# Self-attention: maxima six steps ahead of the exponentials instead of seven, and each quad's turn to rows two steps ahead instead of three

## The edit

LEAD becomes 6. The turn of a quad's maxima stands at the end of the step two before the quad's first shifted score, in place of three before. What hung on the old distance (the wait for the second batch, the zeroing of the value bank, the list of slots for the three banks) moves by one step, and so do the logits of the first batch on TensorE; on ScalarE their exponential moves from the head of step 27 to its middle.

```diff
-    LEAD = 7
+    LEAD = 6
...
-        for step in range(-3, GROUPS):
+        for step in range(-2, GROUPS):
...
-            if step % 4 == 1 and (step + 3) // 4 < B * QUADS:
-                SLOTS_E.append(("max", (step + 3) // 4))
+            if step % 4 == 2 and (step + 2) // 4 < B * QUADS:
+                SLOTS_E.append(("max", (step + 2) // 4))
...
-            SIDE = {22: "norm", 27: "logits", 29: "probs"}
+            SIDE = {22: "norm", 29: "probs"}
...
+                    elif step == 27:
+                        gate(0, "logits")
                     exponential(4 * step + 2)
                     exponential(4 * step + 3)
-                if step % 4 == 1 and (step + 3) // 4 < B * QUADS:
-                    max_rows((step + 3) // 4)
+                if step % 4 == 2 and (step + 2) // 4 < B * QUADS:
+                    max_rows((step + 2) // 4)
...
-                if step == -3:
+                if step == -2:
                     pe.wait_ge(v_ev, B)
                     pe.wait_ge(qk_ev, 2)
...
-                if step >= -3 and step % 4 == 1 and (step + 3) // 4 < B * QUADS:
-                    max_turn((step + 3) // 4)
-                if step == 25:
+                if step >= -2 and step % 4 == 2 and (step + 2) // 4 < B * QUADS:
+                    max_turn((step + 2) // 4)
+                if step == 26:
                     gate(0, "logits")
...
-                if step_ == -4:
+                if step_ == -3:
                     add_v(1)
                     dve.wait_ge(qk_ev, 2)
                     dve.memset(ps[:, 6, :], 0.0).then_inc(pv_zero, 1)
```

## The computation

```python
x = jnp.transpose(xt + conv_b[None, :, None], (0, 2, 1))
qkv = x @ wqkv.T + bqkv
q, k, v = jnp.split(qkv, 3, axis=-1)
...
scores = jnp.einsum('bhqd,bhkd->bhqk', q, k) / jnp.sqrt(jnp.float32(dh))
attn = jax.nn.softmax(scores, axis=-1)
ctx = jnp.einsum('bhqk,bhkd->bhqd', attn, v)
```

## Baseline

| | |
|---|---|
| time, median of 3 | 475.69 us (474.49 to 476.12) |
| profiled execution | 479.45 us, its span 477.6 us |
| TensorE busy (PE) | 399.9 us, 84% |
| VectorE busy (DVE) | 301.0 us, 63% |
| ScalarE busy (ACT) | 249.1 us, 52% |
| row maxima, line 1551, DVE | 64 of 1221 ns, from 228.6 us on |
| exponentials, line 728, ACT | 128 of 598 ns |
| shifted scores, line 1044, PE | 128 of 399 ns, 249.8 to 354.9 us |

### Profiler output for the unedited kernel

How to read it: one execution, slowest core, us unless ns; L and a number is a source line. 1 busy time by engine, 2 the same in 40 slices (tenths; PEclk the granted TensorE clock), 3 DMA queues, 4 the chain that set the end, 5 groups by cost and what they waited for, 6 DMA issues and landing times.

```text
span 477.6 us, 5568 instructions
## 1 busy us (share of the span) xinstructions
PE 399.9 (84%) x1932; PEld 217.5 (46%) x1932; DVE 301.0 (63%) x553; ACT 249.1 (52%) x493; POOL 85.4 (18%) x59
## 2 busy tenths in 40 slices
PE   3789999674588689784859999988999999999994
PEld 2657789432576367753311222232224444444441
DVE  4656985599958769634497888885124644373343
ACT  3664543788714546641217888867872435343340
POOL 7003343001004747700080000004000000000000
PEclk9999999995699869898656999999999999999998
DMA  7921300000000410007304400000021011101200
GB/s 245 247 68 44 133 0 1 1 0 1 0 1 1 139 38 0 3 16 194 54 21 145 101 2 1 3 1 1 2 68 45 0 44 42 47 24 44 60 7 22
DMA packets 24241, 22.31 MB, mean 47 GB/s; under 512 B 9183, under 2 KB 18917, under 8 KB 24213
## 3 DMA queue, kind: packets, MB, share of 16 engines
q1 hardware_dynamic: 23288, 20.94, 16.0%
q10 hardware_dynamic: 925, 1.02, 1.2%
HBM read 18.12 MB, written 3.70 MB: 46 GB/s over the span
## 4 chain that ended last, share of the span: by engine, by line
PE 61%; DVE 18%; ACT 7%; POOL 6%; issue 3%; DMA 3%; SPq 1%; POOLq 0%; ACTq 0%; DVEq 0%
PE ps L1156 12%; PE ps L1167 12%; PE ps L1056 6%; PE ps L967 4%; PE ps L1044 4%; PE ps L930 3%; PE ps L958 3%; DVE nm L1551 3%; POOL reg L473 3%; PE ps L1033 2%; ACT reg L728 2%; POOL reg L454 2%; PE ps L895 2%; PE ps L856 2%; PE ps L937 1%
## 5 line engine op out<-in xcount | busy, mean ns | idle before, releaser
L1551 DVE TENSOR_REDUCE nm<-ps 128x2 f32<-128x1024 f32 x64 | 76.1, 1221 | 19.9 <-PE ps L1033 19.4
L728 ACT ACTIVATE reg<-ps 128x512 f32<-128x512 f32 x128 | 68.6, 598 | 24.8 <-PE ps L1044 24.5
L772 ACT ACTIVATE reg<-ps,cols 128x512 f32<-128x512 f32 x64 | 43.7, 688 | 59.2 <-PE ps L1156 59.2
L1634 DVE TENSOR_TENSOR reg<-reg,ffnT 128x512 f32<-128x512 f32 x64 | 42.9, 691 | 49.5 <-ACT reg L772 35.2
L1156 PE MATMUL ps<-xT,wreg 128*128 128x512 f32 x128 | 61.7, 608 | 0.0
L1167 PE MATMUL ps<-reg,wreg 128*128 128x512 f32 x128 | 57.8, 594 | 0.0
L454 POOL TENSOR_TENSOR reg<-reg,sr 128x1232 f32<-128x1232 f32 x16 | 36.0, 2251 | 40.9 <-DVE sr L1341 32.0
L1044 PE MATMUL ps<-prep,Kst 50*128 50x512 bf16 x128 | 39.2, 399 | 4.4 <-ACT reg L728 4.0
L967 PE MATMUL ps<-vreg,reg 128*128 128x128 f32 x320 | 39.0, 279 | 0.0
L967 PEld LDWEIGHTS ps<-vreg,reg 128*128 128x128 f32 x320 | 37.8, 196 | 0.2 <-issue 0.2
L1167 PEld LDWEIGHTS ps<-reg,wreg 128*128 128x128 f32 x128 | 23.8, 190 | 29.3 <-issue 27.8
(11 more groups left out here) (197 smaller groups left out, 586.2 us busy)
## 6 DMA issues: line engine op xcount, KB each, us to landing
ffnT<-probs_d SPq DMA_DIRECT2D x16, 256.0 KB, 3.1
wreg<-in_L_ffn_w SPq DMA_DIRECT2D x1, 2048.0 KB, 8.9
qk_stacks<-reg SPq DMA_DIRECT2D x8, 192.0 KB, 2.9
prep<-qk_stacks SPq DMA_DIRECT2D x8, 192.0 KB, 4.6
wreg<-in_L_xattn_w_q SPq DMA_DIRECT2D x2, 512.0 KB, 7.3
wreg<-in_L_xattn_w_k SPq DMA_DIRECT2D x2, 512.0 KB, 8.4
wreg<-in_L_xattn_w_v SPq DMA_DIRECT2D x2, 512.0 KB, 7.9
wreg<-in_L_xattn_w_o SPq DMA_DIRECT2D x2, 512.0 KB, 8.1
```

The costliest lines, as they stand in the source:

```text
L728: act.activation(Eb[:, n % NE, :], ps[:, e_bank("scores", n), :], ACT.Exp, scale=SH ** -0.5)\
L772: act.activation(hT[:, y % 2, c, :], ps[:, 2 + n % 2, :], ACT.Relu, bias=cols[:, y % E * EC + c:y % E * EC + c + 1]).then_inc(m_relu, 1)
L1551: dve.tensor_reduce(nm[:, it % 2, 2 * p:2 * p + 2, t], ps[:, bank:bank + 2, :], AX.X, ALU.max, negate=True).then_inc(a_max, 1)
L1634: dve.tensor_tensor(hT[:, y % 2, c, :], hT[:, y % 2, c, :], pbc[:, y % PB], ALU.mult).then_inc(m_scaled, 1)
```

## A guess before measuring

TensorE's instruction order, with short exponential waits, was taken to bound the kernel from the first shifted score. 7 x 0.5 = 3.5 us, less 0.3, plus 0.5, gave 3.7 us slower: 479.2 us, range 475.8 to 482.5.

## Timing with the edit

Slower: a run takes 1.5% more time than it did.

The changed kernel took 483.45 us, the median of 4 runs (479.26 to 486.23), against 475.86 us before: a ratio of 1.0152, 95% interval 1.0084 to 1.022. It is slower: the whole interval lies above 1. Run again beside the experiments, unaltered, it took 482.23 us (10 runs) against 477.37 us: 1.010, interval 1.0068 to 1.0131. The second pair has more runs, so the cost is best taken as about 5 us, and the first figure as its upper side.

The account below looks back on a forecast made before the run.

Parts of the forecast that it names:

- rows of maxima that come too late: Head of each of seven later quads: rows need about 4.3 us, about 3.55 us is left, so TensorE stands still some 0.75 us.
- the sum for each quad: Seven later quads: 0.75 us wait, perhaps 0.25 us got back, so 0.5 us each, 3.5 us in all.
- the way to not slower: Later quads: DMAs land within 3.5 us, waits vanish, 0.2 us saved a quad: 474.5 us; chances faster 0.08, within 0.3% 0.22.
- The rows' landing: Later quads, turn to rows: about 4.3 us, from copy 1.65, second DMA issue 0.58 and store 2.1 us.
- The start: Before the first shifted score: one group fewer of maxima gains 0 to 0.3 us; about 0.5 us of max matmuls moves later.

## Looking back

### Why the prediction was right in its direction and too small in its size

**Direction: right, for another reason in the main.** The forecast was 3.7 us slower, 479.2 us within 475.8 to 482.5 (3.7 us on top of the 475.69 us before would be 479.4). The changed kernel took 483.45 us, 7.6 us over the kernel before in that measurement and 4.9 us in a larger repeat (482.23 against 477.37). The first value lies above the range, the second just inside it. The term that carried the forecast, rows of maxima that come too late, makes only 0.13 us of the 1.09 us that a full quad lost; that the sum still came within about 1.2 us of the repeat's 4.9 us is luck.

**The main cause.** The turn of the maxima lost a place that cost nothing. TensorE has to wait there for VectorE anyway. A few scores further on stands the PV turn (the values' result, turned back to tokens), which takes the PSUM bank of a pair of score matmuls; VectorE has to take the row maxima of that pair first, and so the PV turn starts 1.81 us after the pair, in both kernels. Before, the turn's 0.54 us lay inside that wait. Now the wait is idle (0.76 us) and the turn costs its own time a step later, where ScalarE's copy of the rows has no PV turn to hide behind either (a shifted score waits 0.56 us for it). From one PV turn to the next a full quad takes 12.79 us in place of 11.70. Two runs show it from both sides: with the turn alone put later, and seven groups ahead as before, the quads took the same 12.79 us; with an idle turn of the same size added in the old place, the quads stayed at 12.79 us, so that place is free.

**The step that failed: the sum for each quad.** The prediction put 0.5 us on each of seven quads, all of it for rows that come too late (a wait of 0.75 us less 0.25 us got back). It named ScalarE's copy without a price, and had no term for the turn's own time in its new place; in the way to not slower the move was even a small gain. The loss is 1.09 us in a full quad, and the runs part it by differences: with constant rows that no score has to wait for the quad took 12.66 us, so the rows cost 0.13 us; with the turn put right behind the PV turn, where neither rows nor copy are waited for, it took 12.24 us, so copy and rows together cost 0.55 us (0.42 us for the copy), and the other 0.54 us over before is the length of the turn itself. The five intervals between PV turns that differ hold 5.19 us more (71.61 against 66.42).

**The rows' landing: well estimated, wrongly priced.** About 4.3 us was forecast from turn to rows; from the turn at 286.84 to the score at 290.85 it is 4.01 us. TensorE did wait where a wait of 0.75 us was forecast: 0.40 us by its record, and the matmuls behind the wait start 0.56 us later than with constant rows (2.30 against 1.74 us after the score that waited for ScalarE's copy). But the next step got most of it back: it is 2.17 us long against 2.59 in a plain step, which holds a wait of 0.25 us for an exponential that is missing here. The forecast had this repayment at 0.25 us; it was 0.42.

**The start: the gain came, and was lost again.** A gain of 0 to 0.3 us was forecast there, and a cost of 0.5 us for matmuls moved elsewhere. The first shifted score waited 1.68 us for its rows. In the repeat it still came 0.39 us sooner after the first cut of the maxima than before (5.21 against 5.60 us); in the first trace, where one subtraction of VectorE took 1.06 in place of 0.18 us, it came 0.50 us later (6.10). From the first cut to the first PV turn the changed kernel took 0.42 us more in the repeat and 1.42 us more in the first trace. That this comes from the change is not shown. The granted clock is 0.50 in this stretch and rises to 1.00 at another time in each trace: some 14 us after the first cut before, 16 us in the repeat, 17 us in the first trace. In the run with an idle turn added it rose after some 13.5 us, and the first PV turn came 26.05 us after the cut, although the subtraction was slow there too. With the 5.19 us of the quads the two traces make 5.6 and 6.6 us, beside 4.9 and 7.6 us between medians.

**The other side: fell.** The way to not slower was that the DMAs land in time and the separated copies save 0.2 us a quad. With no wait for rows at all a quad still took 12.66 us, 0.96 us over before; moving the turn off the step with the other copy was not the gain, it was the loss.

**Open.** The total with constant rows was 484.98 us and did not show the shorter quads; its trace has a granted clock of 0.50 in a stretch where the changed kernel has 1.00, and why is not known. Nor is it known why the fifth interval between PV turns lost 1.39 us and the fourth only 0.51.

### What to carry to other kernels

Before moving a small instruction on a busy engine, ask what the engine would do in its place: if the next instruction waits for another engine anyway, the small one is free there and has its full price elsewhere. The profile does not show such a wait as idle time as long as it is filled; look for the distance between the instruction and the one that releases it, and see whether it stays constant from trace to trace. A new wait that the next steps make up for (here 0.40 us of wait, 0.13 us of loss) is not to be summed at its full size.

### What was not expected of the hardware

**A coin toss between VectorE and GpSimd.** VectorE's subtraction of 128x16 starts within 0.01 us of a GpSimd cast at the start of the self-attention in all eight traces. It took 0.18 us in four (the cast 1.08 us) and 1.06 us in the other four (the cast 1.04 us, over within 0.03 us of the subtraction's end). Which of the two started first the rows do not resolve. The Trainium skill, SBUF — State Buffer, section SBUF: two separate sides, says that the port pair which VectorE and GpSimd share is an exclusive lock for a whole instruction, taken by whichever starts first, for VectorE's operations with two SBUF inputs among others, against a GpSimd operation that reads SBUF. This subtraction has two such inputs and the cast reads SBUF; the slow pair, which ends together, agrees with it, and the fast pair only in kind, as the cast is 0.04 us longer beside a subtraction of 0.18 us. In the first trace of the changed kernel it moved the first turn by 0.9 us.

**After a wait of 1.54 us the clock fell.** With the lead alone shortened to six groups and the turn left three steps ahead, TensorE waited 1.54 us in a quad and then ran 7.13 us at a granted clock of 0.52, nearly all of it at 1.2 GHz. In that trace the clock fell to 0.50 within about 1 us after each of the five such waits between 271 and 337 us (four of 1.54 us, one of 2.33), and stayed there for 3 to 7 us. The full quads took 15.1 to 15.5 us in place of 11.70, 3.4 to 3.8 us more, which is over twice the wait, and the kernel took 504.38 us. The Trainium skill, TensorE: Matmul & The Clock Gate, Part 1, says that "the default state is throttled, and activity releases the throttle"; these rows agree in kind. The waits of the changed kernel, 0.40 to 0.76 us, left the clock at 1.00 from 266 to 300 us. A long wait is not the only thing that goes before such a fall: with constant rows the clock fell to 0.50 behind waits of 0.78 and 0.61 us that the changed kernel has too, at a clock of 1.00.
